# Attention on one core: how queries' and keys' parts are laid out for the score matmuls, and when

## The chip, the cores and the metric

The kernel runs on one core of a Trainium2 chip. The metric is the device time of one execution in microseconds (us). The core has five engines that run beside each other: TensorE (PE, with its weight loads shown as PEld), VectorE (DVE), ScalarE (ACT), GpSimd (POOL) and SyncE (SP). Here SyncE only starts transfers; "SPq" is its instruction queue. An engine works through its own instructions in order and waits on semaphores that other engines or transfers raise.

## What is computed

A block of a transformer with adaptive normalization: attention of 16 heads over 4 sequences of 1024 tokens, then a mixture of 8 experts, two a token. The part that matters here is the attention:

```python
latent_kv = x @ w_kv_down
kv = latent_kv @ w_kv_up
k, v = (kv[..., :HD], kv[..., HD:])
...
q = (x @ w_q).reshape(Bx, Tx, N_HEAD, HEAD_SIZE)
att = jnp.einsum('bqhd,bkhd->bhqk', q, k) * scale
att = jnp.where(causal, att, -jnp.inf)
att = jax.nn.softmax(att, axis=-1)
y = jnp.einsum('bhqk,bkhd->bqhd', att, v)
```

with Bx = 4 sequences, Tx = 1024 tokens, 16 heads of 64 channels, everything in float32.

## The kernel before

The kernel has an opening (normalization, latent keys, values, to about 107 us), the attention (to about 1183 us), a stage that projects the attended rows and routes them to experts, and the experts (from about 1360 us). The change is in the attention.

**Pairs.** Two heads of 64 channels fill the 128 partitions, so the attention works in pairs of heads: 8 pairs for each of 4 sequences, NP = 32 pairs in all. The function `both` writes pairs 0 and 1, then a loop over 28 pairs in twos, then pairs 30 and 31. A pair's 1024 queries are 8 blocks of 128; with two heads that makes 16 units u = 0 to 15 (block u // 2, head u % 2). The slot k of a buffer alternates from pair to pair.

**Scores in two parts.** To keep the precision of float32, queries and keys are split: `high` is the value rounded to float32r (ScalarE, line 816), `low` is what is left (VectorE, line 859). Both lie in the one buffer `parts` [128, 2 (high, low), 2 (queries, keys), 1024], the first head on partitions 0 to 63 (`lo`), the second on 64 to 127 (`hi`). A score matmul contracts over 128 partitions: `q_s` holds a head's high queries in one half and its low queries in the other, `k_a` the keys in the same order, `k_b` in the opposite order; two matmuls (line 747) add up the four products. `q_s`, `k_a` and `k_b` are entries 0, 1 and 2 of the buffer `qk[k]` [128, 3, 2 (head), 1024]. They are filled from `parts` by transfers within the core's memory: `lay_out(n, k, c)` sends column half c (512 tokens) of pair n as 12 transfers of 64 partitions by 512 values, 128 KB each (line 660 is the helper `move`), 24 a pair.

**One pair ahead.** While PE works on pair n, it also projects queries and keys of pair n + 1: four rounds r = 0 to 3 (queries and keys of half 0, then of half 1) after the units u = 0, 2, 5, 7 (`PROJECT_AT`; line 727 for queries, 730 for keys). VectorE's `low` of a round follows one unit later and raises `low_done`, four times a pair. ScalarE's `high` of the pair after may overwrite a half of `parts` only when the lay-outs of it have landed (`qk_ready[k][c]`, line 815), and PE's score row u = 0 or 8 waits for the same semaphore (line 743). The weights of a pair's projection are loaded two pairs ahead (`load_weights`, 647 and 648), its values one pair ahead (`load_values`, 653), into the slot of the pair before it, whose last value products PE finishes at u = 3 of the next pair.

**SyncE's order in a pair.** `body` of `sync` (lines 687 to 698) issues: the values of pair n + 1, after a wait for `pv_done`, the last value product of pair n - 1; the weights of pair n + 2; the two halves of lay-outs of pair n + 1; then `spread_scales(n - 1)`: the reciprocal row sums of pair n - 1, ready after u = 12, are written to memory (679), read back spread over partitions (684), and GpSimd multiplies the attended rows with them (712) and stores them as `attended` (714). VectorE's copy (890) into the same buffer waits for that store two pairs later. In the last pair SyncE starts the next stage's loads (`early_loads`) ahead of `spread_scales(30)`.

Of the kernel before, what the change touches and what calls it, by code (L numbers as in the profile page):

```python
# [43 lines left out]
NP = B * PAIRS  # L44
# [8 lines left out]
DMA = 16  # L53


def need(eng, sem, value):

    if isinstance(value, int) and value <= 0:
        return
    eng.wait_ge(sem, value)  # L60
# [63 lines left out]
def block_kernel(nc, x, wkd, wku, wq, wo, wg, gamma, beta, w1, b1, w2, b2, c, wmod, out):  # L124
    top = ExitStack()
    with top:
# [51 lines left out]
        with ExitStack() as mem:  # L178
# [3 lines left out]
            with ExitStack() as first:  # L182
# [12 lines left out]
                nc, sb, sem, mem, shared, xf, outf, y_d, wo, wg, w2, w_all, w_in, rows_d, hT, latT, ident, mhalf,  # L195
                before_me, ones_bf, iota_e, base_e, mod_d, counts, idb, pad, iota_t, steps, tri8, plan_e, plan_r)
            attention = attend(nc, sb, sem, mem, shared, wq, wku, v_d, y_d, r_d, hT, latT, ident, causal,
                               early_loads, early_tile)
            rest, first_loads = experts(nc, sb, sem, mem, shared, left, w1, w_all, w_in, rows_d, gain_d, outf, b2, ident,
# [370 lines left out]
def attend(nc, sb, sem, mem, shared, wq, wku, v_d, y_d, r_d, hT, latT, ident, causal, early_loads, early_tile):  # L570
# [3 lines left out]
    arena, qk, parts, again, p_s, p_t, p_y, p_p, taken = shared  # L574
    q_s = [qk[k][:, 0, :, :] for k in range(2)]
    k_a = [qk[k][:, 1, :, :] for k in range(2)]
    k_b = [qk[k][:, 2, :, :] for k in range(2)]
    high = parts[:, 0, :, :]
    low = parts[:, 1, :, :]
# [16 lines left out]
    qk_ready = taken["qk_ready"]  # L596
# [3 lines left out]
    low_done = sem("a_low_done")  # L600
# [11 lines left out]
    scales_out = sem("a_scales_out")  # L612
    scales_in = sem("a_scales_in")
    scaled = sem("a_scaled")
    QK = 12 * DMA
    NA, ND = ACT_BEFORE[NR], DVE_BEFORE[NR]

    def both(eng, body):


        body(0, 0)
        body(1, 1)
        with eng.Fori(1, NP // 2 - 1) as m:
            body(2 * m, 0)
            body(2 * m + 1, 1)
        body(NP - 2, 0)
        body(NP - 1, 1)

    def half(n, k):

        return n // 2 if isinstance(n, int) else (n - k) // 2

    def column(n):

        return (n // PAIRS) * T

    def is_first(n):
        return isinstance(n, int) and n == 0

    def is_last(n):  # L640
        return isinstance(n, int) and n == NP - 1

    def sync(sp):
        def load_weights(n, k):
            p = n % PAIRS
            need(sp, projected, 4 * (n - 1))
            sp.dma_start(w_q[:, k, :, :], wq[:, ds(p * P, P)].rearrange("(k p) n -> p k n", p=P)).then_inc(w_ready[k], DMA)
            sp.dma_start(w_k[:, k, :], wku[:, ds(p * P, P)]).then_inc(w_ready[k], DMA)

        def load_values(n, k):  # L650
            p = n % PAIRS
            need(sp, pv_done, QT * (n - 1))
            sp.dma_start(vals[:, k, :, :], v_d[ds(column(n), T), ds(p * P, P)].rearrange("(j p) n -> p j n", p=P)).then_inc(v_ready[k], DMA)

        def lay_out(n, k, c):

            lo, hi = slice(0, D), slice(D, P)
            col = slice(c * 512, (c + 1) * 512)
            def move(dst, src):
                sp.dma_start(dst.bitcast(F32), src.bitcast(F32)).then_inc(qk_ready[k][c], DMA)  # L660
            sp.wait_ge(low_done, 4 * n + 2 * c + 1)
            move(q_s[k][lo, 0, col], high[lo, 0, col])
            move(q_s[k][hi, 0, col], low[lo, 0, col])
            move(q_s[k][hi, 1, col], high[hi, 0, col])
            move(q_s[k][lo, 1, col], low[hi, 0, col])
            sp.wait_ge(low_done, 4 * n + 2 * c + 2)
            move(k_a[k][lo, 0, col], high[lo, 1, col])
            move(k_a[k][hi, 0, col], low[lo, 1, col])
            move(k_a[k][hi, 1, col], high[hi, 1, col])
            move(k_a[k][lo, 1, col], low[hi, 1, col])  # L670
            move(k_b[k][hi, 0, col], high[lo, 1, col])
            move(k_b[k][lo, 0, col], low[lo, 1, col])
            move(k_b[k][lo, 1, col], high[hi, 1, col])
            move(k_b[k][hi, 1, col], low[hi, 1, col])

        def spread_scales(n):

            sp.wait_ge(invT_copied, n + 1)
            sp.dma_start(r_d[ds(n, 1), :, :].rearrange("a u q -> (a u) q"), rinvT[:, :]).then_inc(scales_out, DMA)
            sp.wait_ge(scales_out, DMA * (n + 1))  # L680
            need(sp, scaled, n)
            for h in range(2):
                rows = r_d[ds(n, 1), :, :].rearrange("a (i h) q -> a h i q", h=2)[:, h, :, :]
                sp.dma_start(scales[h * D:(h + 1) * D, :].rearrange("p (i q) -> p i q", q=P),
                             rows.broadcast_to([D, QT, P])).then_inc(scales_in, DMA)

        def body(n, k):
            if not is_last(n):
                load_values(n + 1, 1 - k)
            if not (isinstance(n, int) and n >= NP - 2):  # L690
                load_weights(n + 2, k)
            if not is_last(n):
                lay_out(n + 1, 1 - k, 0)
                lay_out(n + 1, 1 - k, 1)
            if is_last(n):
                early_loads(sp)
            if not is_first(n):
                spread_scales(n - 1)

        load_weights(0, 0)  # L700
        load_weights(1, 1)
        load_values(0, 0)
        lay_out(0, 0, 0)
        lay_out(0, 0, 1)
        both(sp, body)
        spread_scales(NP - 1)

# [9 lines left out]
    def tensor(pe):  # L717
# [22 lines left out]
        def score(n, k, u):  # L740
            i, h = u // 2, u % 2
            if u == 0 or u == QT:
                pe.wait_ge(qk_ready[k][u // QT], QK * (half(n, k) + 1))
            need(pe, max_done, UNITS * n + u - 1)
# [66 lines left out]
    def scalar(act):  # L811
        def part_high(n, k, r):
            act.wait_ge(projected, 4 * n + r + 1)
            if r % 2 == 0 and not is_first(n):
                act.wait_ge(qk_ready[1 - k][r // 2], QK * (half(n - 1, 1 - k) + 1))
            act.copy(high[:, r % 2, (r // 2) * 512:(r // 2 + 1) * 512], p_p[:, :]).then_inc(high_done, 1)  # L816
# [120 lines left out]
def after(nc, sb, sem, mem, shared, xf, outf, y_d, wo, wg, w2, w_all, w_in, rows_d, hT, latT, ident, mhalf,  # L937
# [3 lines left out]
    arena, qk, parts, again, p_s, p_t, p_y, p_p, taken = shared  # L941
# [92 lines left out]
    def load(sp, g):  # L1034
        b, half = g // GB, g % GB
        if half == 0:
            for k in range(2):
                sp.wait_ge(taken["y_out"][k], DMA * PAIRS // 2 * (b + 1))
        for i in range(2):
            need(sp, o_done, 2 * g - 1 + i)  # L1040
            sp.dma_start(y_t[:, i, :, :], y_d[b * PAIRS:(b + 1) * PAIRS, :, half * (G * P) + i * 2 * P:half * (G * P) + (i + 1) * 2 * P]
                         .rearrange("a p t -> p a t")).then_inc(y_in[i], DMA)
        need(sp, x1_done, g - 1)
        sp.dma_start(xt[:, g % 2, :, :], xf[tokens(g), :].rearrange("(j p) c -> p j c", p=P)).then_inc(x_in[g % 2], DMA)

    def load_gains(eng, b):
        eng.dma_start(mod_bc[:, b, :, :].rearrange("p a c -> p (a c)"),
                      mod_d[b, 2 * C:6 * C].partition_broadcast(P)).then_inc(bc_in[b], DMA)

    def early_loads(sp):  # L1050

        sp.wait_ge(taken["s_done"], UNITS * (NP - 1))
        sp.dma_start(w_o[:, :, :], wo.rearrange("(a p) n -> p a n", p=P)).then_inc(o_in, DMA)
        for c in range(2):
            sp.wait_ge(taken["qk_ready"][1][c], 12 * DMA * NP // 2)
        load(sp, 0)
        sp.wait_ge(taken["projected"], 4 * NP)
        load_gains(sp, 0)
# [168 lines left out]
    def vector(dve):  # L1227
# [101 lines left out]
        for g in range(GROUPS):  # L1329
# [44 lines left out]
    left = {"o_done": o_done, "o_taken": o_taken, "sent": sent, "sent_all": ALL * GROUPS // 2, "null_out": null_out, "padded": padded,  # L1374
            "plan_done": plan_done, "base_out": base_out, "again": again[:, 6 * T + 2 * TOP * G * PW:12 * T], "latT": latT[:, cut.at:]}
    return (sync, gpsimd, tensor, scalar, vector), early_loads, early_tile, left


# [257 lines left out]
```

## Time and profile before

| | us |
|---|---|
| median of 3 runs | 1899.18 |
| lowest and highest of them | 1895.98, 1899.5 |
| profiled execution, its own time | 1897.16 |
| its span, first to last instruction | 1895.1 |

| engine | busy us | share of the span |
|---|---|---|
| PE (matmuls) | 1805.0 | 95% |
| PEld (weight loads) | 1476.8 | 78% |
| DVE | 1096.2 | 58% |
| ACT | 832.6 | 44% |
| POOL | 419.1 | 22% |

The rows below are from the profiled execution; times are from its span's start. A row of a timeline reads: start, duration, engine, line, operation, written<-read, shapes, how many; in brackets the engine's idle time before it and who ended it. Ends of matmuls are modelled, so a PE that looks busy need not be at its peak. The chain of work that ended last is followed back from the last instruction, each piece to what released it. A slice is a stretch of time with the engines' busy time in it, the clock that TensorE was granted (1.00 is 2.4 GHz, 0.50 is 1.2 GHz), the mean busy share of the 16 transfer engines (packets can overlap, so it may pass 1), and what they moved in GB/s.

### The profile page before, as it was taken

The numbers are of one execution on the slowest core, as the hardware profiler recorded it, in microseconds if no ns is written. First come the engines' busy times: TensorE is split into PE (matmuls) and PEld (weight loads), VectorE is DVE, ScalarE is ACT, GpSimd is POOL, SyncE is SP. The second block draws the span as 40 slices with busy tenths as digits, with TensorE's granted clock in tenths as the row PEclk, the third lists the DMA queues.
The fourth block names the chain that finished last, engine by engine and source line by source line (L and its number), as shares of the span: only waits on it lengthen the run. The fifth ranks groups of instructions, "written<-read, shape, count | busy, mean of one in ns | idle before, by whom it ended". The sixth has DMA issues, their size and how long they took to land.

```text
span 1895.1 us, 46352 instructions
## 1 busy us (share of the span) xinstructions
PE 1805.0 (95%) x13484; PEld 1476.8 (78%) x13485; DVE 1096.2 (58%) x3469; ACT 832.6 (44%) x2023; POOL 419.1 (22%) x483
## 2 busy tenths in 40 slices
PE   6979999999999999999999999997399999999997
PEld 3437777777778777777778778886399999999997
DVE  4626666666667676666667675788433333333332
ACT  1326666666666666666666664222111111111111
POOL 1100101010010101010100101377533434343433
PEclk9989999999999999999999999999599999999999
DMA  4675575656656575756666565679677777788774
GB/s 154 250 210 130 135 174 131 165 135 162 150 145 160 137 170 126 171 141 157 144 152 160 137 161 148 207 232 322 236 190 195 199 196 200 200 195 201 190 195 115
DMA packets 240453, 330.56 MB, mean 174 GB/s; under 512 B 24256, under 2 KB 159276, under 8 KB 240272
## 3 DMA queue, kind: packets, MB, share of 16 engines
q1 hardware_dynamic: 213456, 279.54, 53.9%
q0 software_dynamic: 21312, 42.98, 11.6%
q10 hardware_dynamic: 5632, 7.40, 1.1%
q8 instruction: 25, 0.41, 0.1%
q14 instruction: 28, 0.23, 0.0%
HBM read 173.05 MB, written 57.03 MB: 121 GB/s over the span
## 4 chain that ended last, share of the span: by engine, by line
PE 82%; DVE 4%; DMA 2%; POOL 2%; issue 2%; SPq 1%; ACT 1%; DVEq 0%; POOLq 0%; ACTq 0%
PE p_s L747 16%; PE p_y L776 15%; PE p_t L762 13%; PE p_s L1516 13%; PE p_t L1527 13%; PE p_p L727 6%; PE p_p L730 3%; POOL expert_rows L1099 1%; PE p_t L1505 1%; PE p_s L1125 1%; DMA expert_rows<-again,c_posu 1%; DVE c_st L1240 1%; DMA again<-expert_rows 1%; DVE again L1325 1%; ACT again L1207 0%
## 5 line engine op out<-in xcount | busy, mean ns | idle before, releaser
L868 DVE CUSTOM_DVE_ANT_0 arena<-p_s,causal 128x640 f32<-128x640 f32 (+7 forms) x512 | 385.4, 753 | 302.9 <-issue 238.0
L747 PE MATMUL p_s<-qk 128*128 128x512 f32 (+2 forms) x1536 | 452.4, 404 | 1.0 <-DMA qk<-parts 1.0
L823 ACT ACTIVATE arena<-arena,a_nmax 128x640 f32<-128x640 f32 (+7 forms) x512 | 398.8, 779 | 62.4 <-DVE a_nmax L868 55.0
L747 PEld LDWEIGHTS p_s<-qk 128*128 128x128 f32 x1536 | 260.6, 190 | 111.4 <-issue 75.1
L762 PE MATMUL p_t<-ident,arena 128*128 128x128 f32 x2304 | 336.7, 273 | 0.1
L776 PE MATMUL p_y<-arena 128*64 128x128 f32 x4608 | 308.1, 278 | 2.3 <-DVE arena L890 2.3
L836 ACT COPY arena<-p_t 128x512 f32<-128x512 f32 (+3 forms) x448 | 191.4, 457 | 259.5 <-PE p_t L762 259.4
L762 PEld LDWEIGHTS p_t<-ident,arena 128*128 128x128 f32 x2304 | 272.4, 140 | 27.1 <-ACT arena L823 0.5
L712 POOL TENSOR_TENSOR arena<-arena 128x1024 f32<-128x1024 f32 x32 | 75.3, 2353 | 985.3 <-DMA arena<-row_scales 985.3
L776 PEld LDWEIGHTS p_y<-arena 128*64 128x64 f32 x4608 | 246.3, 136 | 45.1 <-issue 44.6
L1557 ACT ACTIVATE again<-p_s,channels 128x128 f32<-128x128 f32 x284 | 80.9, 368 | 456.0 <-PE p_s L1516 456.0
L1516 PEld LDWEIGHTS p_s<-again 128*128 128x128 f32 x2272 | 267.6, 194 | 6.2 <-DVE again L1571 1.4
L1516 PE MATMUL p_s<-again 128*128 128x128 f32 x2272 | 268.2, 277 | 2.0 <-issue 1.0
L1527 PE MATMUL p_t<-arena,again 128*128 x1136 | 257.4, 380 | 1.6 <-DVE again L1577 0.8
L1527 PEld LDWEIGHTS p_t<-arena,again 128*128 128x128 f32 x1136 | 210.6, 190 | 27.9 <-issue 2.5
L1486 POOL DMA_INDIRECT out_dram<-latT,e_name x71 | 113.7, 1601 | 307.7 <-DVE latT L1583 293.7
L883 DVE COPY arena<-p_t 128x512 f32<-128x512 f32 (+1 forms) x320 | 178.5, 591 | 4.4 <-PE p_t L762 0.6
L1571 DVE TENSOR_SCALAR again<-p_t,channels 128x128 f32<-128x128 f32 x142 | 51.8, 407 | 219.7 <-PE p_t L1505 219.7
L727 PE MATMUL p_p<-hT,a_wq 128*128 (+1 forms) x256 | 128.8, 627 | 7.9 <-DMA a_wk<-in_L_attn_w_kv_up_dram 6.5
L1125 PE MATMUL p_s<-again 128*128 128x256 f32 x512 | 115.3, 382 | 0.0
L1125 PEld LDWEIGHTS p_s<-again 128*128 128x128 f32 x512 | 95.7, 190 | 12.3 <-issue 0.3
L816 ACT CAST parts<-p_p 128x512 fp32r<-128x512 f32 x128 | 74.7, 584 | 68.7 <-PE p_p L727 64.4
(157 smaller groups left out, 1484.4 us busy)
## 6 DMA issues: line engine op xcount, KB each, us to landing
qk<-parts SPq DMA_DIRECT2D x768, 128.0 KB, 2.9
again<-in_L_ffn_W_dram SPq DMA_DIRECT2D x71, 1024.0 KB, 8.2
values<-b_v SPq DMA_DIRECT2D x32, 512.0 KB, 2.9
arena<-values SPq DMA_DIRECT2D x32, 512.0 KB, 4.2
arena<-row_scales SPq DMA_DIRECT2D x64, 256.0 KB, 4.1
attended<-arena POOLq DMA_DIRECT2D x32, 512.0 KB, 2.9
again<-attended SPq DMA_DIRECT2D x16, 1024.0 KB, 5.9
again<-expert_rows SPq DMA_DIRECT2D x71, 129.5 KB, 3.2
```

The lines of the kernel that those rows point to most:

```text
L727: mm = pe.matmul(p_p[:, :], w_q[:, k, kc, :], hT[:, kc, ds(at, 512)], start=(kc == 0), stop=(kc == KC - 1))
L747: mm = pe.matmul(p_s[h][:, at:at + w], q_s[k][:, h, i * P:(i + 1) * P], keys[:, h, at:at + w], start=(part == 0), stop=(part == 1))
L762: mm = pe.transpose(p_t[:, (at % 2) * 512 + (j % 4) * P:(at % 2) * 512 + (j % 4 + 1) * P], prob[:, u % 4, j * P:(j + 1) * P], ident[:, :])
L776: mm = pe.matmul(p_y[h * D:(h + 1) * D, 0:P], vals[:, k, j, h * D:(h + 1) * D], probT[:, i % 2, h, j, :], start=(j == 0), stop=(j == i), s ...
L823: act.activation(prob[:, u % 4, 0:w], scor[:, u % 2, 0:w], ACT.Exp, scale=-1.0, bias=nmax[:, k, u:u + 1], accum_out=rsum[:, k, u:u + 1]).t ...
L836: act.copy(probT[:, i % 2, h, 4 * r:4 * r + blocks, :].rearrange("p j c -> p (j c)"), p_t[:, (at % 2) * 512:(at % 2) * 512 + blocks * P]). ...
L868: dve.tensor_tensor_reduce(out=scor[:, h, 0:w], in0=p_s[h][:, 0:w], in1=causal[:, T - w:T], scale=-SCALE, scalar=3e38, op0=ALU.add, op1=AL ...
L883: dve.tensor_copy(probT[:, i % 2, h, 4 * r:4 * r + blocks, :].rearrange("p j c -> p (j c)"), p_t[:, (at % 2) * 512:(at % 2) * 512 + blocks ...
L1125: mm = pe.matmul(p_o[g % 2][:, j * C:(j + 1) * C], y_t[:, j // 2, a, (j % 2) * P:(j % 2 + 1) * P], w_o[:, a, :], start=(a == 0), stop=(a = ...
L1486: pool.indirect_dma_start(outf[:, :], bass.IndirectOffsetOnAxis(ap=name[:, j % 4, 0:1].bitcast(U32), axis=0), yo[:, j % 2, :], None, bound ...
L1516: mm = pe.matmul(p_h[k][:, f * P:(f + 1) * P], w1_t[:, k, c, f * P:(f + 1) * P], xT[:, c, :], start=(c == 0), stop=(c == KC - 1))
L1527: mm = pe.matmul(p_o[:, 0:C], hT[:, k, f, :], w_all[:, ds(e, 1), f * C:(f + 1) * C].rearrange("p a n -> p (a n)"), start=(f == 0), stop=(f ...
```

## The change

In `lay_out`, a query part and the key part of the same partitions go in one transfer of 64 partitions by 2 by 512 values into entries 0 and 1 of `qk[k]` (`q_s` and `k_a`); `k_b` keeps its four transfers. That makes 8 requests a half and 16 a pair instead of 24, for the same bytes, and the semaphore counts follow (`QK` from 12 to 8 times 16). All of them wait for `low_done` of the keys' round; the wait for the queries' round alone is gone. In `body`, the two halves of lay-outs stand ahead of the values and the weights instead of behind them.

```diff
--- before.py
+++ after.py
@@ -612,7 +612,7 @@
     scales_out = sem("a_scales_out")
     scales_in = sem("a_scales_in")
     scaled = sem("a_scaled")
-    QK = 12 * DMA
+    QK = 8 * DMA
     NA, ND = ACT_BEFORE[NR], DVE_BEFORE[NR]
 
     def both(eng, body):
@@ -658,16 +658,11 @@
             col = slice(c * 512, (c + 1) * 512)
             def move(dst, src):
                 sp.dma_start(dst.bitcast(F32), src.bitcast(F32)).then_inc(qk_ready[k][c], DMA)
-            sp.wait_ge(low_done, 4 * n + 2 * c + 1)
-            move(q_s[k][lo, 0, col], high[lo, 0, col])
-            move(q_s[k][hi, 0, col], low[lo, 0, col])
-            move(q_s[k][hi, 1, col], high[hi, 0, col])
-            move(q_s[k][lo, 1, col], low[hi, 0, col])
             sp.wait_ge(low_done, 4 * n + 2 * c + 2)
-            move(k_a[k][lo, 0, col], high[lo, 1, col])
-            move(k_a[k][hi, 0, col], low[lo, 1, col])
-            move(k_a[k][hi, 1, col], high[hi, 1, col])
-            move(k_a[k][lo, 1, col], low[hi, 1, col])
+            move(qk[k][lo, 0:2, 0, col], parts[lo, 0, :, col])
+            move(qk[k][hi, 0:2, 0, col], parts[lo, 1, :, col])
+            move(qk[k][hi, 0:2, 1, col], parts[hi, 0, :, col])
+            move(qk[k][lo, 0:2, 1, col], parts[hi, 1, :, col])
             move(k_b[k][hi, 0, col], high[lo, 1, col])
             move(k_b[k][lo, 0, col], low[lo, 1, col])
             move(k_b[k][lo, 1, col], high[hi, 1, col])
@@ -686,12 +681,11 @@
 
         def body(n, k):
             if not is_last(n):
+                lay_out(n + 1, 1 - k, 0)
+                lay_out(n + 1, 1 - k, 1)
                 load_values(n + 1, 1 - k)
             if not (isinstance(n, int) and n >= NP - 2):
                 load_weights(n + 2, k)
-            if not is_last(n):
-                lay_out(n + 1, 1 - k, 0)
-                lay_out(n + 1, 1 - k, 1)
             if is_last(n):
                 early_loads(sp)
             if not is_first(n):
@@ -1052,7 +1046,7 @@
         sp.wait_ge(taken["s_done"], UNITS * (NP - 1))
         sp.dma_start(w_o[:, :, :], wo.rearrange("(a p) n -> p a n", p=P)).then_inc(o_in, DMA)
         for c in range(2):
-            sp.wait_ge(taken["qk_ready"][1][c], 12 * DMA * NP // 2)
+            sp.wait_ge(taken["qk_ready"][1][c], 8 * DMA * NP // 2)
         load(sp, 0)
         sp.wait_ge(taken["projected"], 4 * NP)
         load_gains(sp, 0)
```

What SyncE issues, in three places. First, the start, ahead of pair 0; `arena<-values` is the load of the values, `qk<-parts` the lay-outs, difference of the two kernels:

```order
 L653 DMA arena<-values 128x8x128
-L660 DMA qk<-parts 64x512 x24
+L660 DMA qk<-parts 64x2x512 x4
+L660 DMA qk<-parts 64x512 x4
+L660 DMA qk<-parts 64x2x512 x4
+L660 DMA qk<-parts 64x512 x4
```

The first half of pair 0 is one group of four double and four single transfers, the second half another.

Second, one pair of the loop, before. `a_wq` and `a_wk` are the weights; a REGISTER_ALU ahead of lay-outs computes the value of a wait:

```order
L653 DMA arena<-values 128x8x128
L60 REGISTER_ALU
L647 ISA
L647 DMA a_wq<-in_L_attn_w_q_dram 128x2x128
L648 DMA a_wk<-in_L_attn_w_kv_up_dram 128x128
L661 REGISTER_ALU
L660 DMA qk<-parts 64x512 x4
L666 REGISTER_ALU
L660 DMA qk<-parts 64x512 x8
```

(the second half's four rows repeat the last four). The same pair after:

```order
L660 DMA qk<-parts 64x2x512 x4
L660 DMA qk<-parts 64x512 x4
L661 REGISTER_ALU
L660 DMA qk<-parts 64x2x512 x4
L660 DMA qk<-parts 64x512 x4
L60 REGISTER_ALU
L653 ISA
L653 REGISTER_ALU
L653 DMA arena<-values 128x8x128
L647 ISA
L647 DMA a_wq<-in_L_attn_w_q_dram 128x2x128
L648 DMA a_wk<-in_L_attn_w_kv_up_dram 128x128
```

Values and weights moved behind both halves of lay-outs; the row scales follow in both kernels.

Third, pair 30 and the begin of pair 31, before (`row_scales` are the scales of pair 29, `again<-...` the first loads of the next stage):

```order
L653 DMA arena<-values 128x8x128
L660 DMA qk<-parts 64x512 x24
L679 DMA row_scales<-a_rinvT 16x128
L684 DMA arena<-row_scales 64x8x128 x2
L1053 DMA again<-in_L_attn_w_out_dram 128x8x256
```

and after:

```order
L660 DMA qk<-parts 64x2x512 x4
L660 DMA qk<-parts 64x512 x4
L653 DMA arena<-values 128x8x128
L674 DMA row_scales<-a_rinvT 16x128
L679 DMA arena<-row_scales 64x8x128 x2
L1047 DMA again<-in_L_attn_w_out_dram 128x8x256
```

(one of the two halves of lay-outs shown). The values moved from the head of the pair to right ahead of the scales.

## Rows read from the trace of the kernel before

**Rows 1.** Costliest groups: busy, mean ns | idle, what ended it.

```profile
L747 PE MATMUL p_s<-qk 128*128 128x512 f32 (+2 forms) x1536 | 452.4, 404 | 1.0 <-DMA qk<-parts 1.0
```

**Rows 2.** SyncE's own waits, whole kernel: us in total, times, longest.

```profile
SPq L653 <- PE p_y L776: 343.8, 30, 16.5
```

**Rows 3.** Chain of work that ended last: start, us, what.

```profile
399.23 1.91 PE p_p L727 x4
...
431.95 1.91 PE p_p L727 x4
...
1118.83 1.91 PE p_p L727 x4
```

**Rows 4.** Timeline of SyncE's queue, one pair in steady state.

```profile
397.93 0.38 SPq L653 DMA_DIRECT2D arena<-values  x1
...
399.10 0.42 SPq L648 DMA_DIRECT2D a_wk<-in_L_attn_w_kv_up_dram  x1
399.63 15.43 SPq L660 DMA_DIRECT2D qk<-parts  x24
415.29 0.41 SPq L679 DMA_DIRECT2D row_scales<-a_rinvT  x1
```

**Rows 5.** Timeline of DVE, the same pair.

```profile
395.94 0.69 DVE L859 TENSOR_TENSOR parts<-p_p,parts 128x512 fp32r<-128x512 f32 x1
...
403.96 0.28 DVE L890 COPY arena<-p_y 128x128 f32<-128x128 f32 x1
...
405.86 0.69 DVE L859 TENSOR_TENSOR parts<-p_p,parts 128x512 fp32r<-128x512 f32 x1
...
413.42 0.27 DVE L901 COPY a_rinvT<-p_p 16x128 f32<-16x128 f32 x1
```

**Rows 6.** Timeline of PE, the next pair's first projection.

```profile
421.92 1.88 PE L727 MATMUL p_p<-hT,a_wq 128*128 x4
```

**Rows 7.** Slices: PE, PEld, DVE, ACT, POOL busy, PE clock, transfer share, GB/s.

```profile
400.00:402.00 2.00, 2.00 (x9) 1.24 (x8) 0.34 (x2) 0.88 (x3) 0.00 (x0) 1.00 1.12 311
...
406.00:408.00 2.00, 2.00 (x21) 1.57 (x21) 2.00 (x6) 1.54 (x4) 0.00 (x0) 1.00 1.01 226
```

**Rows 8.** Lines 660 and 684, issue on SyncE's queue: ns min/median/max.

```profile
L660 SPq DMA_DIRECT2D qk<-parts x768: 467/597/1827, 118.8 to 1132.5; - x192
...
L684 SPq DMA_DIRECT2D arena<-row_scales x64: 595/666/717, 189.3 to 1181.0; - x64
```

**Rows 9.** Transfers of the page: count, KB each, median us to landing.

```profile
arena<-row_scales SPq DMA_DIRECT2D x64, 256.0 KB, 4.1
...
a_wk<-in_L_attn_w_kv_up_dram SPq DMA_DIRECT2D x32, 64.0 KB, 4.2
...
row_scales<-a_rinvT SPq DMA_DIRECT2D x32, 8.0 KB, 1.8
```

**Rows 10.** Timeline of all engines at the start of the attention.

```profile
118.76 15.31 SPq L660 DMA_DIRECT2D qk<-parts  x24
...
120.57 0.69 DVE L859 TENSOR_TENSOR parts<-p_p,parts 128x512 fp32r<-128x512 f32 x1 [1.83 <-ACT parts L816]
...
128.19 0.80 PE L747 MATMUL p_s<-qk 128*128 128x256 f32 x2 [0.97 <-DMA qk<-parts]
```

**Rows 11.** Slices at the start, columns as in rows 7.

```profile
127.60:131.00 3.40, 2.81 (x5) 1.66 (x6) 0.99 (x3) 0.74 (x3) 0.00 (x0) 0.50 0.91 203
...
134.40:137.80 3.40, 3.38 (x18) 1.99 (x17) 2.17 (x8) 2.64 (x10) 0.00 (x0) 1.00 0.91 247
```

**Rows 12.** Chain of work that ended last, pairs 30 and 31.

```profile
1133.41 3.27 DMA row_scales<-a_rinvT
...
1141.79 2.37 POOL arena L712
...
1144.79 7.97 DMA attended<-arena
```

**Rows 13.** Timeline of PE, pair 31.

```profile
1153.29 0.66 PE L776 MATMUL p_y<-arena 128*64 128x128 f32 x8 [2.27 <-DVE arena L890]
```

## The prediction

> **What bounds the kernel now.** I read the profile from coarse to fine. First the costliest groups of the page, for TensorE (PE): its score matmuls (line 747) stood idle 1.0 us in all for the lay-outs `qk<-parts` that this change merges [rows 1]. So whatever the change saves there, at most 1.0 us of it is a wait of PE now. Second, the list of SyncE's own waits: its queue (SPq) waits 343.8 us, 30 times, at line 653, the load of the values, until PE has finished the previous pair's values [rows 2]. That is not on PE's path by itself; what matters is who comes after SPq. Third, one pair in steady state, on SPq, DVE and PE. PE reaches the same projection (line 727) at 399.23 and 431.95: the period is 32.72 us, and nothing in it but PE's own work stands in the chain [rows 3]. SPq starts its 24 lay-outs at 399.63 and needs 15.43 us for them, 0.643 us each [rows 4], although the first half of the parts was ready some 3 us before. Fourth, the two ends of the attention, because they are the only places where PE does wait for a transfer: at the start for pair 0's lay-outs [rows 10], and in the last pair for `attended` [rows 12, 13].
>
> **Part 1, merging (line 660).** A query part and a key part of the same partitions go in one transfer: of 12 transfers a half, 8 remain, 4 of twice the bytes. The bytes stay: 12 pieces of 128 KB (131,072 bytes). No trace shows a 64x2x512 transfer's issue. Below, its cost is that of 64x512 (0.597 us) or of the 64x8x128 scales (0.666 us, eight runs a partition) [rows 8]; above, two single issues, 1.28 us. I take 0.65, since more runs a partition cost next to nothing in the scales' row, so a half takes 4 x 0.65 + 4 x 0.64 = 5.2 us of SPq, against 7.7 now, and 7.7 at the upper end. The data are another matter: at 0.643 us a piece they already flow at 204 GB/s, the slice at 406 to 408 us shows 226 GB/s with the engines' share at 1.01, and the slice with the values' load in it 311 GB/s [rows 7]. A half's data so need 7.7, 7.0 or 5.1 us; I take 7.0, the slice in which only lay-outs run.
>
> Does fewer requests mean less time on the transfer engines? The rows say no: both kinds of slice are full with the engines' share at or over 1.0 [rows 7]. By the Trainium skill, "DMA: Bandwidth & Descriptors", section "Rules for kernel authors", transfers to disjoint partition halves serialize over the same 16 engines, and many small ones should be coalesced; this merge joins columns and leaves the halves apart, so by the first rule it wins nothing, by the second it would win something at each pair. The full slices go with the first.
>
> **Part 2, the order in the steady state.** Now SPq is held at the values' load until 397.93, then issues values, two weights and all lay-outs without a pause, so they always come late [rows 4]. After the change it is held by `low_done` instead: the first half goes when r=1 is low (DVE, 395.94 + 0.69 = 396.63), and is out by 401.8; the second when r=3 is low, at 405.86 + 0.69 = 406.55 [rows 5]. So SPq has 4.7 us of idle time there that it had not. Queued behind that new wait are the values, the weights and the scales. Each has a user:
> - Values of the next pair: they end up on SPq near 411.8 instead of 397.93, and are wanted five score rows into the next pair, by 431.95. Hidden with some 15 us after the landing of a few us.
> - Weights two pairs ahead: issued 399.10 now, wanted by the first projection of the next pair at 421.92 [rows 4, 6]. After: 406.55 + 5.2 = 411.8, plus 1.17 (values to key weights, 397.93 to 399.10), landing 4.2 us later [rows 9]: 417.2, or 419.6 with the dearer issue. With the data in the engines' queue: 7.0 us of lay-outs, 512 KB of values at 311 GB/s 1.7 us, the weights 0.6 us, so about 418. Hidden, with 2.3 to 4.7 us to spare. If this cover went, every microsecond would be paid about 30 times.
> - Row scales: their source is ready at 413.42 + 0.27 = 413.69 [rows 5], while SPq issues them at 415.29 now because of the lay-outs [rows 4]; after, between 413.7 and 416.0, behind data. Their write (1.8 us), the read (4.1), GpSimd's product (2.37) and the store (7.97 in the slowest case) follow [rows 9, 12], 16 us; the buffer that the store frees is wanted by DVE's copy at 403.96 + 32.72 = 436.7 [rows 5], 21 us after. Hidden, with 5 us.
> - ScalarE's next `high` copy waits for lay-outs that now land earlier.
> So the 28 pairs of the loop and their neighbours change by 0. Here the merge and the move hide behind PE.
>
> **Part 3, the start.** Pair 0's first half now sends four query pieces at 118.76, while PE makes the keys, and the other eight from 121.3 (r=1 is low at 120.57 + 0.69 = 121.26); PE starts at 128.19, after 0.97 us of waiting for them [rows 10]. After, all twelve wait for 121.26. The bytes of four pieces move out from under PE's work: 4 x 0.64 = 2.6 us later at today's pace; 12 x 0.58 - 8 x 0.64 = 1.8 at 226 GB/s; 12 x 0.42 - 8 x 0.64 = -0.1 at 311 GB/s. I take 2.2. All of it is bare, since PE has nothing else. But half comes back: from 127.6 to 134.4 us TensorE is granted 0.50 (1.2 GHz), then 1.00 (2.4 GHz) [rows 11]; if the clock rises at the same moment, 2.2 us lost at half speed are 1.1 us of work. It may instead stay at 0.50 for one more slice of 3.4 us, which adds 1.7. Term: **+1.1**, bounds -0.1 and 2.6 + 1.7 = 4.3.
>
> **Part 4, the last two pairs.** In the pair before the last, the row scales are issued at 1133.41, as soon as they are ready; through GpSimd they lead to the store `attended` at 1144.79, 7.97 us long because the early loads for the next stage run beside it, and the last pair's PE stands still 2.27 us for the buffer it frees [rows 12, 13]. The row-scales write landed after 3.27 us there. After, SPq is free at 1126.15 (the 406.55 of the steady pair, moved by 1118.83 - 399.23 = 719.6) [rows 3] + 5.2 + 0.4 for the values = 1131.8, or 1134.2 at the dear issue: 0 to 0.8 us late. But 512 KB of values, loaded first until now, lie ahead in the queue: lay-outs and values are through at about 1136.1, the scales' write could land at 1136.1 + 1.8 [rows 9], 1.2 us after today's 1136.68. Everything behind shifts with it and PE feels all. Term: **+0.6**, bounds -2.3 (the whole stall gone) and +1.2 + 0.8 = 2.0.
>
> **Sum.** 0 + 1.1 + 0.6 = +1.7 us. The profiled execution took 1897.16 us (span 1895.1, 2.06 outside), 2.0 under the median 1899.18 of the other three (1895.98 to 1899.5). All four have a mean of 1897.96; with +1.7 that gives **1899.7**. On the profiled execution's own scale it would be 1898.9.
>
> **Rivals.**
> *Weights late (slower).* One mechanism: the second half's wait holds the weights' load until PE needs them. It decides where 406.55 + 4s + 2.57 + 1.17 + 4.2 passes 421.92, that is at a merged issue of s = 1.86 us. At s = 2.1 the loss is 1.0 us a pair, 30 us in all: 1928. For it: a lay-out issue of 1.83 us does occur, the longest of 768 [rows 8]. Against: the median is 0.597. Chance 0.05.
> *The ends cost their upper bounds (slower).* The clock stays at 0.50 a slice longer and the scales land behind the values: 4.3 + 2.0 = +6.3, 1904.3. For it: the slices at 0.50 follow PE's idle stretches, and there will be a longer one [rows 11]. Against: PE was 2.81 us busy in 3.4 in the first slow slice too. Over 0.2% only if most of both comes; chance 0.13.
> *Coalescing gains (faster).* Data at 311 GB/s: the start costs nothing, the 1.0 us wait and the tail's 2.3 us stall go: -3.3, 1894.7 on the mean. For it: the slice at 311 GB/s. Against: that slice holds the values' load from memory, not lay-outs alone [rows 7]. It mostly stays within 0.2%; chance 0.12, of which 0.05 beyond.
> *The change does not do what it says*, for instance a merged transfer costs SPq what two did and saves nothing: 2.6 us at the start, halved, and 0.8 + 0.6 at the tail, +2.7, 1900.7. Chance 0.10, inside the "same" band.
>
> **How the numbers follow.** 0.2% of 1898 is 3.8 us, about what a measurement of this kernel can tell from no change. My forecast (0 to +3.5) has 0.60. Same: 0.60 + 0.10 + 0.07 of the fast rival = 0.77; slower 0.05 + 0.13 = 0.18; faster 0.05. The range runs from the fast rival's upper part, with the runs' own scatter, 1895.8, to the ends' upper bounds, 1904.3; the late weights lie outside.
>
> **What would show it.** In the profile after: the period between the same projections stays 32.7; SPq idles in front of the second half and at no time does PE wait for `a_wq` or `a_wk` past pair 1; merged issues of about 0.65 us; PE's first score matmul at 129.5 to 131; the values loaded after the lay-outs; PE's stall in the last pair 2 to 4 us. A period that differs by 0.1 us would make me wrong by 3 us, whatever the ends do.

## The result: 0.32% slower, and the profile after

| | us |
|---|---|
| before, median of 7 runs | 1898.55 (1894.4 to 1902.49) |
| after, median of 7 runs | 1903.56 (1902.51 to 1907.66) |
| ratio after to before | 1.0032, 95% interval [1.0021, 1.0043] |
| profiled execution after, its span | 1903.2 |

The ratio is +6.1 us, between 4.0 and 8.2. The time lies in the stated range; the forecast was "no change that can be measured", at 0.77, and the change is slower. The traced execution before took 1897.16 us, the one after 1905.28: 8.1 us apart, more than the runs' 6.1. Line numbers of the changed kernel are 5 lower than those of before behind the lay-outs (679 is now 674) and 6 lower behind `body` of `sync` (890 is now 884).

First the costliest groups and the transfers of the page of the changed kernel; columns as in [rows 1] and [rows 9].

```profile
L741 PE MATMUL p_s<-qk 128*128 128x512 f32 (+2 forms) x1536 | 453.5, 404 | 3.0 <-DMA qk<-parts 3.0
...
L770 PE MATMUL p_y<-arena 128*64 128x128 f32 x4608 | 308.7, 278 | 3.6 <-DVE arena L884 3.6
...
qk<-parts SPq DMA_DIRECT2D x256, 256.0 KB, 4.5
```

PE's wait for the lay-outs went from 1.0 to 3.0 us, and its wait for DVE's copy ahead of the value products from 2.3 to 3.6. These are the two ends that the prediction named. Both are small, and their growth, 3.3 us more, does not reach 6.1.

SyncE's own waits, changed kernel: us in total, times, longest.

```profile
SPq L660 <- DVE parts L853: 340.0, 64, 13.7
...
SPq L679 <- DMA row_scales<-a_rinvT: 89.0, 32, 4.2
```

The wait of line 653 [rows 2] became one for `low_done`, of about the same total. The wait for the row scales' own write is the one that grew: 89.0 us, against 41.5 before.

The loop, in the chain of work that ended last (columns as in [rows 3]), and on SyncE's queue (as in [rows 4]):

```profile
404.22 1.91 PE p_p L721 x4
...
436.94 1.91 PE p_p L721 x4
...
1123.81 1.91 PE p_p L721 x4
```

```profile
401.64 17.02 SPq L660 DMA_DIRECT2D qk<-parts  x16
419.19 0.39 SPq L653 DMA_DIRECT2D arena<-values  x1
419.85 0.42 SPq L647 DMA_DIRECT2D a_wq<-in_L_attn_w_q_dram  x1
420.36 0.41 SPq L648 DMA_DIRECT2D a_wk<-in_L_attn_w_kv_up_dram  x1
420.98 0.38 SPq L674 DMA_DIRECT2D row_scales<-a_rinvT  x1
```

The period is 436.94 - 404.22 = 32.72 us, as before, and (1123.81 - 404.22) / 22 = 32.71 over 22 pairs. The key weights go out at 420.36 and land 3.9 us later, at 424.3; their projection is due near 404.22 + 22.69 = 426.9 (399.23 to 421.92 before, [rows 3, 6]). So 2.6 us are left, near the lower end of the 2.3 to 4.7 that the prediction worked out, and nothing in the loop waits for them.

**Two stretches.** Traces differ where the two kernels do the same work. In the opening, ahead of the attention, PE's first projection starts at 113.61 before and 115.55 after (112.73 to 116.16 over the kernels below); behind the attention the traces differ by up to 5.5 us (e3 and e10, e8 left out). So I compare stretches inside the attention:

- *start*: from PE's first projection to its projection after u = 5 of pair 0's turn. Before 137.56 - 113.61 = 23.95; after 142.56 - 115.55 = 27.01.
- *tail*: from PE's projection after u = 5 of pair 30's turn to the first matmul of the next stage (line 1125 of before). Before 1170.50 - 1118.83 = 51.67; after 1179.48 - 1123.81 = 55.67.

That is 3.1 + 4.0 = 7.1 us, inside the runs' 4.0 to 8.2. Each is the reading of one trace, and not all of it is the change's.

The start, timeline of all engines, changed kernel:

```profile
120.73 2.07 PE L724 MATMUL p_p<-latT,a_wk 128*128 128x512 f32 x2 [1.40 <-DVE parts L853]
...
123.46 0.69 DVE L853 TENSOR_TENSOR parts<-p_p,parts 128x512 fp32r<-128x512 f32 x1 [2.78 <-ACT parts L810]
124.18 24.61 SPq L660 DMA_DIRECT2D qk<-parts  x24
...
133.49 0.80 PE L741 MATMUL p_s<-qk 128*128 128x256 f32 x2 [2.97 <-DMA qk<-parts]
```

From the moment the keys' round is low (123.46 + 0.69 = 124.15) to the first score matmul it takes 9.34 us, where it took 128.19 - 121.26 = 6.93 [rows 10]: 2.4 us more, for the four pieces that used to leave earlier. The rest of the start is two other parts. Ahead of the keys' low round it took 124.15 - 115.55 = 8.60 us against 121.26 - 113.61 = 7.65: the keys' projection above takes 2.07 us, where before (timeline of PE) it is

```profile
118.79 1.12 PE L730 MATMUL p_p<-latT,a_wk 128*128 128x512 f32 x2 [1.40 <-DVE parts L859]
```

This 0.95 us can't be the change's: the slice from 117 to 119 us before has a granted clock of 0.92 already, the one from 119 to 121 after still 0.50, and the first transfer that differs goes out at 118.76. Behind the first score matmul it took 9.07 us against 9.37: 0.3 us came back.

The tail, in the chain of work that ended last, changed kernel (start, us, what):

```profile
1131.25 0.62 SPq L660
...
1131.91 0.62 SPq L660
...
1132.57 0.70 SPq L660
...
1133.31 1.36 SPq L660
...
1134.71 1.18 SPq L660
...
1135.93 1.11 SPq L660
...
1138.38 0.59 SPq L653
...
1139.01 4.57 DMA row_scales<-a_rinvT
...
1144.31 4.34 DMA arena<-row_scales
...
1151.74 7.36 DMA attended<-arena
```

The three first merged issues cost 0.62 to 0.70 us each, as estimated; then the fourth costs 1.36 and the two single ones after it 1.18 and 1.11. The half is out after 1138.34 - 1131.25 = 7.1 us: twelve pieces of 131,072 bytes at 222 GB/s, close to the 226 of the slice with lay-outs alone [rows 7]. So the issues of a half take as long together as its data.

The scales' write goes out 0.62 us later than before, counted from pair 30's projection (1139.01 - 1123.81 = 15.20 against 14.58), and lands 1.3 us later still (4.57 against 3.27): 1.9 us in all. The store behind it takes 7.36 us instead of 7.97 [rows 12], so PE feels 1.35 of them.

PE after its stall, and the slices with the granted clock (columns as in [rows 7]), changed kernel:

```profile
1159.63 1.12 PE L770 MATMUL p_y<-arena 128*64 128x128 f32 x8 [3.62 <-DVE arena L884]
```

```profile
1156.00:1158.00 2.00, 0.00 (x1) 0.00 (x0) 0.00 (x0) 0.00 (x0) 0.00 (x0) 1.00 1.03 388
1158.00:1160.00 2.00, 0.37 (x4) 0.40 (x6) 0.81 (x2) 0.00 (x0) 0.00 (x0) 0.68 1.10 387
1160.00:1162.00 2.00, 2.00 (x12) 1.48 (x9) 1.36 (x6) 1.52 (x4) 0.00 (x0) 0.50 0.39 150
1162.00:1164.00 2.00, 2.00 (x9) 1.81 (x9) 0.83 (x2) 0.78 (x2) 0.00 (x0) 0.50 0.01 4
1164.00:1166.00 2.00, 2.00 (x19) 1.67 (x17) 1.39 (x3) 1.15 (x3) 0.00 (x0) 0.61 0.00 0
1166.00:1168.00 2.00, 2.00 (x18) 1.65 (x13) 1.04 (x3) 0.78 (x3) 0.00 (x0) 1.00 0.00 0
```

The stall is 1.35 us longer than the 2.27 of [rows 13]. The other 2.6 us (1179.48 - 1159.63 = 19.85 against 1170.50 - 1153.29 = 17.21) of the tail come behind it: the clock falls to 0.50 (1.2 GHz) before PE resumes and stays there into the slice from 1164. The eight value products take 1.12 us where [rows 13] has 0.66. This was not in the prediction.

### The profile page after: what moved, and what is told of

It is laid out like the page before. It is cut to its first block, busy times and chain, and to the rows that moved or that the text cites. A ratio compares the mean times of both kernels' runs of the same rounds, so it can differ in the third digit from the quotient of the medians.

```text
span 1903.2 us, 46012 instructions
## 1 busy us (share of the span) xinstructions
PE 1807.0 (95%) x13484; PEld 1476.8 (78%) x13485; DVE 1095.9 (58%) x3469; ACT 833.2 (44%) x2023; POOL 419.2 (22%) x483
## 4 chain that ended last, share of the span: by engine, by line
PE 81%; DVE 4%; POOL 2%; DMA 2%; issue 2%; SPq 1%; ACT 0%; DVEq 0%; POOLq 0%; ACTq 0%
PE p_s L741 16%; PE p_y L770 15%; PE p_t L756 13%; PE p_s L1510 13%; PE p_t L1521 13%; PE p_p L721 6%; PE p_p L724 3%; POOL expert_rows L1093 1%; PE p_t L1499 1%; PE p_s L1119 1%; SPq L660 1%; DVE c_st L1234 1%; DVE again L1319 1%; DVE latT L1255 1%; DMA again<-expert_rows 1%
## 5 line engine op out<-in xcount | busy, mean ns | idle before, releaser
L1565 DVE TENSOR_SCALAR again<-p_t,channels 128x128 f32<-128x128 f32 x142 | 51.8, 406 | 219.2 <-PE p_t L1499 219.2
```

## Experiments

All were built from one of the two kernels, and their stretches are read as above, in one trace each. A traced execution can lie several us off its kernel's median: 3.6 above it in e2 (the slowest of 12), 3.6 below it in e5, 2.2 below it in e1. So the ratios say what a kernel costs, and the stretches where.

| run | against before, 95% interval | start | tail | PE's stall in pair 31 |
|---|---|---|---|---|
| before | | 23.95 | 51.67 | 2.27 |
| after | 1.0032 [1.0021, 1.0043] | 27.01 | 55.67 | 3.62 |
| e1 merging only | 1.0021 [1.0012, 1.0029] | 25.66 | 53.09 | 2.17 |
| e2 order only | 1.0001 [0.9992, 1.0009] | 24.69 | 52.98 | 2.13 |
| e3 start undone | 1.0023 [1.0015, 1.0032] | 24.93 | 55.97 | 4.26 |
| e4 tail undone | 1.0018 [1.0009, 1.0027] | 26.82 | 51.28 | 1.88 |
| e5 both undone | 1.0001 [0.9991, 1.0010] | 23.96 | 51.47 | 2.08 |
| e6 after, store first | 0.9993 [0.9985, 1.0002] | 26.89 | 49.30 | none |
| e7 before, store first | 0.9982 [0.9971, 0.9992] | 25.06 | 49.30 | none |
| e8 weights last | 1.0671 [1.0649, 1.0693] | | | |
| e9 all mended | 0.9996 [0.9987, 1.0005] | 24.81 | 49.32 | none |
| e10 changed again | one run, 1910.48 us | 27.05 | 55.95 | 3.77 |

The theory: the loss sits in the two ends of the attention, and the loop costs nothing. Rivals: merged transfers cost a little in each pair; the loss is a difference of the opening; the slice at 0.50 is chance.

The start of every trace in three parts, in us: to the keys' low round (the same code in all), from there to the first score matmul, and from there to the projection after u = 5:

| first half of pair 0 | kernels | to the keys' low | to the first score | to the projection |
|---|---|---|---|---|
| one wait, merged | after, e1, e4, e6, e10 | 8.60, 7.52, 8.60, 8.60, 8.60 | 9.34, 9.32, 9.34, 9.33, 9.38 | 9.07, 8.82, 8.88, 8.96, 9.07 |
| queries first | before, e2, e3, e5, e7, e9 | 7.65, 8.60, 7.51, 7.65, 7.65, 7.40 | 6.93, 6.82, 6.91, 6.94, 6.90, 6.90 | 9.37, 9.27, 10.51, 9.37, 10.51, 10.51 |
| difference of the means | | 0.6 | 2.4 | -1.0 |

The middle part is the wait, and it is 2.4 us in every trace. The first part has two lengths in both kinds of kernel and is not the change's.

**e1, merging only.** The changed kernel with SyncE's order of before:

```diff
             if not is_last(n):
-                lay_out(n + 1, 1 - k, 0)
-                lay_out(n + 1, 1 - k, 1)
                 load_values(n + 1, 1 - k)
             if not (isinstance(n, int) and n >= NP - 2):
                 load_weights(n + 2, k)
+            if not is_last(n):
+                lay_out(n + 1, 1 - k, 0)
+                lay_out(n + 1, 1 - k, 1)
```

> Merged transfers (16 a pair), SyncE's order of the kernel before. I measure two stretches: start = from PE's first projection to its projection after u = 5 of pair 0 (23.95 us before, 27.01 after the change), tail = from PE's projection after u = 5 of pair 30 to the next stage's first matmul (51.75 before, 55.74 after). Theory 1 (the loss sits in the two ends, the start from merging, the tail from the order): start near 27, period 32.71, tail near 51.8, total about +3 us on before. Rival (merged transfers cost everywhere): period over 32.71, total +6 or more. Rival (the loss is only a difference of the opening, ahead of the attention): start and tail both as before.

+4.0 us by the ratio (2.3 to 5.5): two thirds of the changed kernel's loss come with merging alone. Start 25.66, 1.3 us under what was expected and 1.7 over before; tail 53.09, 1.3 over what was expected. The period in its chain is 32.70. PE's stall of 2.17 us is as long as before, yet this time a slice at 0.50 follows (slices, e1):

```profile
1152.00:1154.00 2.00, 0.00 (x0) 0.01 (x1) 0.42 (x2) 0.00 (x0) 0.00 (x0) 1.00 1.08 378
1154.00:1156.00 2.00, 1.98 (x10) 1.57 (x11) 1.76 (x6) 1.49 (x4) 0.00 (x0) 0.50 0.65 243
1156.00:1158.00 2.00, 2.00 (x11) 1.81 (x9) 0.83 (x2) 0.44 (x2) 0.00 (x0) 0.65 0.03 12
```

So a stall near 2.2 us may or may not bring the clock down.

**e2, order only.** The kernel before with the lay-outs ahead of values and weights, single transfers, the queries on their own wait:

```diff
             if not is_last(n):
+                lay_out(n + 1, 1 - k, 0)
+                lay_out(n + 1, 1 - k, 1)
                 load_values(n + 1, 1 - k)
             if not (isinstance(n, int) and n >= NP - 2):
                 load_weights(n + 2, k)
-            if not is_last(n):
-                lay_out(n + 1, 1 - k, 0)
-                lay_out(n + 1, 1 - k, 1)
```

> Lay-outs ahead of values and weights, but 24 single transfers a pair and the queries sent on their own wait, as before. Theory 1: start near 24.0 as before, period 32.71, tail near 55.7 as after the change, since the row scales queue behind lay-outs and values and PE's longer stall takes the clock down; total about +4 us. Rival (the tail's loss comes from the merged transfers' dearer issue, not from the order): tail near 51.8, total 0.

Here the theory missed: the tail is 52.98 and not 55.7, and the total is that of before. The chain of e2, in the pairs at the end, says why:

```profile
1136.51 3.42 DMA row_scales<-a_rinvT
...
1140.65 4.71 DMA arena<-row_scales
```

The traced execution is the slowest of e2's twelve, so its tail speaks against the theory all the more. The scales go out 1136.51 - 1121.92 = 14.59 us after the projection, as before (1133.41 - 1118.83 = 14.58), and after the change 1139.01 - 1123.81 = 15.20. They land after 3.42 us (3.27 before, 4.57 after the change). With the queries on their own wait, four of the twelve pieces of the second half leave one round earlier, and the transfer engines are that far ahead when the values and the scales come. So the order alone does not make the scales late; it takes the order and the merged wait together. The rival blamed the merged transfers' dearer issue. The total of 0 was its number, but its mechanism is not seen: behind the last low round e2 issues its eight pieces from 1129.4 to 1134.34, some 0.62 us each, and the changed kernel its twelve in 7.1 us, 0.59 each. Nor was its tail of 51.8 met: the 1.3 us over before are again a short slice at 0.50 behind a stall of 2.13 us (slices, e2):

```profile
1156.00:1158.00 2.00, 1.75 (x10) 1.35 (x11) 1.99 (x7) 1.25 (x3) 0.00 (x0) 0.52 0.69 252
1158.00:1160.00 2.00, 2.00 (x10) 1.85 (x9) 0.83 (x2) 0.51 (x3) 0.00 (x0) 0.62 0.05 18
1160.00:1162.00 2.00, 2.00 (x21) 1.59 (x20) 1.43 (x4) 1.73 (x4) 0.00 (x0) 1.00 0.00 0
```

**e3, start undone.** The changed kernel, but in pair 0's first half the queries' four transfers go on the queries' own wait, counted on a semaphore of their own that PE and ScalarE also wait for:

```diff
+            if is_first(n) and c == 0:
+                sp.wait_ge(low_done, 1)
+                move_q(q_s[k][lo, 0, col], high[lo, 0, col])
...
+                sp.wait_ge(low_done, 2)
+                move(k_a[k][lo, 0, col], high[lo, 1, col])
...
```

> The changed kernel, but pair 0's first half sends its query parts on the queries' own wait, ahead of the keys, as before; all else as changed. Theory 1: start back to about 24.0 (2.4 us less wait for the lay-outs, the rest clock), tail stays near 55.7, total about 3 us under the changed kernel, +3 on before. Rival (the start's difference is chance of the clock's phase, not the merged wait): start stays between 26 and 27.5.

Start 24.93, 2.1 us under the changed kernel, where 24.0 was expected; the wait itself is back at 6.91 us, and the third part is longer, 10.51 us. Tail 55.97, unchanged. In its timeline the first score matmul starts 127.79 - 113.37 = 14.42 us after the first projection, against 17.94 in the changed kernel and 14.58 before:

```profile
127.79 0.83 PE L758 MATMUL p_s<-qk 128*128 128x256 f32 x2
```

The total, 1.0023, is 1.7 us under the changed kernel where 3 were expected, within the intervals.

**e4, tail undone.** The changed kernel, but in pair 30 alone the values are loaded ahead of the lay-outs:

```diff
-            if not is_last(n):
+            if isinstance(n, int) and n == NP - 2:
+                load_values(n + 1, 1 - k)
+                lay_out(n + 1, 1 - k, 0)
+                lay_out(n + 1, 1 - k, 1)
+            elif not is_last(n):
```

> The changed kernel, but in pair 30 alone the values are loaded ahead of the lay-outs, as before. Theory 1 (512 KB of values ahead of the row scales' write, and SyncE's wait for the second half): the store of pair 29 ends 1 to 2 us earlier relative to PE, PE's stall 2 to 3 us, no slice at 0.50 after it, tail near 52; total about 4 us under the changed kernel, +2 to +3 on before. Rival (SyncE's wait for the second half alone makes the scales late, the values ahead do nothing): tail near 55, total as changed.

Tail 51.28, 4.4 us under the changed kernel, start as changed (26.82). PE's stall and the slices after it, e4:

```profile
1155.60 0.66 PE L774 MATMUL p_y<-arena 128*64 128x128 f32 x8 [1.88 <-DVE arena L888]
```

```profile
1154.00:1156.00 2.00, 0.40 (x8) 0.43 (x8) 0.83 (x4) 0.00 (x0) 0.00 (x0) 1.00 1.09 381
1156.00:1158.00 2.00, 2.00 (x17) 1.64 (x13) 2.00 (x7) 1.86 (x5) 0.00 (x0) 1.00 0.62 231
```

No slice at 0.50. One load of 512 KB moved back in one of 32 pairs takes away the tail's loss. The total fell by 0.14%, 2.7 us of the 4 expected.

**e5, both undone.** e3 and e4 together; 28 pairs of the loop still run merged and in the new order.

> The changed kernel with both repairs: pair 0's queries on their own wait, pair 30's values first. 28 pairs of the loop run merged and in the new order. Theory 1 (nothing but the two ends costs): start 24, period 32.71, tail 52, total equal to before within 0.1%. Rival (part of the 6 us is spread over the kernel): +2 us or more stays.

As expected: 1.0001 [0.9991, 1.0010], start 23.96, tail 51.47. The loop's part of the 6 us is 0, within 1.9 us. e5 is 3.2 us under e4, which differs from it only by the start.

**e6, the store first, after the change.** In the last pair SyncE waits for the store of pair 29's attended rows before it starts the next stage's loads:

```diff
             if is_last(n):
+                sp.wait_ge(y_out[1], DMA * (NP // 2 - 1))
                 early_loads(sp)
```

> The changed kernel, but in the last pair SyncE waits for the store of pair 29's attended rows before it starts the next stage's 4 MB of loads. Theory 1 (the store takes 7.4 us only because these loads run beside it, and PE's stall is what takes the clock down): store about 2.9 us, so it ends 4.5 us earlier, PE's stall 0 or under 1 us, no slice at 0.50 there, tail about 49.5 to 51; total about 5 us under the changed kernel, +1 on before. Rival (the loads, started some 5 us later, come late for the next stage's first matmuls): tail stays over 54. Rival (clock fell for another reason than the stall): a slice at 0.50 in the last pair stays.

Tail 49.30, no stall of PE. The store starts at 1151.50; DVE's copy follows at once (timeline of all engines, e6):

```profile
1151.50 0.58 POOL L709 DMA_DIRECT2D attended<-arena  x1 [0.65 <-POOL arena L707]
1154.90 0.39 SPq L1048 DMA_DIRECT2D again<-in_L_attn_w_out_dram  x1
1154.98 0.29 DVE L885 COPY arena<-p_y 128x128 f32<-128x128 f32 x1 [0.97 <-DMA attended<-arena]
```

The store takes 3.4 us instead of 7.36, DVE's wait is 0.97 us instead of 4.85 and hidden, all four slices from 1152 to 1160 us show a clock of 1.00. The loads start 10 us later than in the changed kernel and still come in time: the next stage's stretch from its first matmul (1172.78) to its first transposes (line 1141) at 1255.62 is 82.84 us, against 1262.34 - 1179.48 = 82.86. The ratio, 0.9993, is 7.4 us under the changed kernel's 1.0032: the stall of 3.6 us and its clock, 6.4 in the tail.

**e7, the store first, before the change.** The same line in the kernel before.

> The kernel before with the same wait for the store ahead of the next stage's loads. Theory 1: the 2.3 us stall of PE goes, tail about 49.5, total -2 to -2.5 us on before. Rival (loads come late for the next stage): 0 or slower.

0.9982 [0.9971, 0.9992], 3.4 us faster than before, against 2.4 in the tail. This is the version whose interval lies below the kernel before.

**e8, weights last.** The changed kernel with the weights behind the row scales:

```diff
-            if not (isinstance(n, int) and n >= NP - 2):
-                load_weights(n + 2, k)
             if is_last(n):
                 early_loads(sp)
             if not is_first(n):
                 spread_scales(n - 1)
+            if not (isinstance(n, int) and n >= NP - 2):
+                load_weights(n + 2, k)
```

> The changed kernel with the weights behind the row scales too, about 5.6 us later on SyncE. In the changed kernel the key weights are issued at 420.36 and wanted by the next pair's first projection near 426.9. Theory (landing 4.2 us after issue, the cover that the prediction named): issue near 426, landing near 430, PE waits about 3 us in each of about 29 pairs, period near 36, total +90 to +110 us. Rival (landing takes under 1 us more than the gap, or PE's wait is absorbed by slack elsewhere): period 32.7, total unchanged.

1.0671, +127 us, more than the 90 to 110 expected. In e8 the key weights are issued at 420.79, land 3.54 us later, and PE stands still (waits of the whole kernel, then the timeline of PE, then the slices):

```profile
PE p_p L721 <- DMA a_wk<-in_L_attn_w_kv_up_dram: 84.1, 30, 6.6
```

```profile
424.61 3.17 PE L721 MATMUL p_p<-hT,a_wq 128*128 x4 [2.71 <-DMA a_wk<-in_L_attn_w_kv_up_dram]
```

```profile
422.00:424.00 2.00, 0.00 (x0) 0.00 (x0) 0.00 (x0) 1.04 (x4) 0.08 (x1) 1.00 0.89 158
424.00:426.00 2.00, 1.40 (x3) 0.65 (x4) 0.00 (x0) 0.00 (x0) 2.00 (x1) 0.81 0.00 0
426.00:428.00 2.00, 2.00 (x6) 0.97 (x4) 0.00 (x0) 0.06 (x1) 0.83 (x2) 0.50 0.00 0
```

The waits are 84.1 - 6.6 (the first, ahead of pair 0) = 77.5 us in 29 pairs, 2.7 each, as expected; the total is 127. The same projection stands at 350.11 in the chain, and 24 pairs on at 1236.02: a period of 36.91 us, 4.20 over 32.71. Beyond the wait that is 1.5 us a pair, and in the pair shown the clock reads 0.81, 0.50 and 0.83 in the three slices behind the stall. So the cover that the prediction named is real and a few microseconds thick, and its loss costs over half as much again as the stall.

**e9, all mended.** e3's start and e6's wait in the changed kernel.

> The changed kernel with pair 0's queries sent on their own wait and the next stage's loads behind the store of pair 29. Theory (the two ends are all there is, and the store, alone, leaves room for the later row scales): start 24 to 25, tail 49.3 with no stall of PE, total as the kernel before with the store first, about -2.5 to -3.5 us on before. Rival (merging or the new order still costs something in the loop): -1 or more.

Start 24.81 and tail 49.32 as expected; the ratio is 0.9996 [0.9987, 1.0005], 0.8 us faster where 2.5 to 3.5 were expected: the number is the rival's. By its intervals e9 is told apart neither from before nor from e7, nor from e6, which has the unmended start. So whether merging or the new order costs the last microsecond or two in the loop stays open.

**e10, the changed kernel again**, for a second trace.

> The changed kernel once more, for a second trace. Theory: first score matmul about 17.9 us after PE's first projection, a stall of PE in pair 31 of 3.5 to 4.5 us followed by a slice of 6.8 us at 0.50, tail near 55.7. Rival (the slice at 0.50 was chance, not the longer stall's doing): tail 53 or less with the stall as long.

Timeline of PE and slices, e10:

```profile
1159.75 1.12 PE L770 MATMUL p_y<-arena 128*64 128x128 f32 x8 [3.77 <-DVE arena L884]
```

```profile
1160.00:1162.00 2.00, 2.00 (x11) 1.49 (x10) 1.49 (x6) 1.52 (x4) 0.00 (x0) 0.50 0.85 309
1162.00:1164.00 2.00, 2.00 (x10) 1.81 (x9) 0.83 (x2) 0.66 (x2) 0.00 (x0) 0.50 0.04 16
```

Start 27.05, tail 55.95, as in the first trace. The whole execution is 5.2 us longer than that one (1910.48 against 1905.28), and all of it lies behind the attention, where nothing was changed: 1908.5 - 1179.73 = 728.8 us against 1903.2 - 1179.48 = 723.7. All three stalls over 3.5 us (after, e3, e10) are followed by a long stretch at 0.50, of the five between 1.88 and 2.27 us two are (e1, e2), by a shorter one, and where PE does not stall (e6, e7, e9) none is.

## Why the prediction was right and wrong

- **What bounds the kernel** held. PE bounds the loop, its period did not move, and the two ends were the only places where the change could be felt.
- **Part 1, merging.** The issue was sized at 5.2 us a half and took 7.1, close to the upper end of 7.7; the data were sized at 7.0 us, and that was right. What merging saved on SyncE's queue, 7.7 - 7.1 = 0.6 us a half, shows nowhere in the time. Two rules of the Trainium skill were weighed there ("DMA: Bandwidth & Descriptors", "Rules for kernel authors"). The trace agrees with the one on halves that share the 16 engines: merged, a half flows at 222 GB/s, no faster than the 226 of single pieces [rows 7].
- **Part 2, the loop at 0** held: period 32.71, and e5 at 1.0001, within 1.9 us. The weights' cover, put at 2.3 to 4.7 us, was 2.6; e8 took it away, and the price of losing it was put too low, at the wait alone.
- **Part 3, the start, +1.1.** The stretch is 2.1 us longer over all traces, but 0.6 of that lies ahead of the change's first transfer. The wait, sized at 2.2, is 2.4, and 1.0 of it comes back behind the first score matmul: +1.5, inside the bounds. The three pairs of kernels that differ by this alone give 1.7 (after and e3), 3.2 (e4 and e5) and -0.6 us (e6 and e9) in the runs, 1.4 in the mean, each known to some 2.5 us. So "half comes back" was near enough. That it comes back by the clock was argued, and no run shows it by itself.
- **Part 4, the tail, +0.6, is the step that failed.** The mechanism was right: the values lie ahead of the scales' write, the scales land late, the store behind them holds PE. The scales landed 1.9 us later, near the upper bound of 2.0, and the stall grew by 1.35 us. (The prediction's 1136.1 for lay-outs and values is 1.2 us over its own terms, 1126.15 + 7.0 + 1.7 = 1134.9.) What was left out is what the longer stall does to TensorE's clock, 2.6 us. The prediction priced the clock at the start, where PE already ran at 0.50 [rows 11], and not in the tail, where no slice of before showed it. The term measured +4.0 (+3.8 between the means of the three traces with a stall over 3.5 us and the five with one of about 2) and lies outside its bounds of -2.3 to 2.0; e3 and e5, which differ by the values of pair 30 alone, are 4.2 us apart in the runs. The prediction also took the order for the cause; e2 shows that the order needs the merged wait beside it.
- **The sum** was +1.7 and the measurement is +6.1; 1.5 + 4.0 = 5.5 of it are accounted for. That the time still lies in the stated range is partly luck: its upper end is the rival "the ends cost their upper bounds", +6.3 at a chance of 0.13, and the rival had the clock at the start, while it came in the tail. "Weights late" and "coalescing gains" did not happen; that the change does not do what it says did in part, since SyncE saves only 0.6 us of issue a half.

## What to carry to other kernels

When a change only moves work that lies under the bound engine, look for its ends: the first and last turn of a pipeline have less cover than the middle, and here they made the 6 us, to within 1.9. Price a stall of a TensorE that runs at 2.4 GHz with its clock: 1.35 us more of idle time cost 4.0 us, and in e8 2.7 us a pair cost 4.2. And look at what the next stage's early loads run beside: 4 MB of them stretched a store from 3.4 to 7.4 us on which TensorE waited, and holding them back for it made the kernel before 3.4 us faster.

## What the runs showed of the hardware that was not expected

- The cost of an issue on SyncE's queue is not fixed: in the tail the merged lay-outs cost 0.62, 0.62, 0.70, then 1.36 us, and the single ones behind them 1.18 and 1.11 us, then 0.60 [rows 8 has a median of 0.597], 7.1 us for twelve pieces, the pace of their data (the same pattern in e3).
- Stalls of 3.6 to 4.3 us of a TensorE at 1.00 are followed by some 6.8 us at 0.50 in three traces of three, stalls of about 2 us by some 3.4 us in two of five.
- The write of 8 KB of row scales in pair 30 lands after 3.27 us before (3.72 in e1, 3.54 in e4), with lay-outs alone ahead of it, and after 4.57 us (4.75 in e3) with a merged half and then 512 KB of values ahead. In e2, with the values ahead too, but SyncE idle for 1.5 us before the write, it is 3.42 us.
